# Second attention of a four-layer block: one pipeline over 32 heads with scores in both orientations

## The chip, the cores and the metric

The kernel runs on one core of a Trainium2 chip. The metric is the device time of one execution in microseconds, as the median over runs. The engines are named as the profile names them: PE (TensorE), DVE (VectorE), ACT (ScalarE), POOL (GpSimd) and SP (SyncE, which here only issues DMAs).

## The reference

A residual stream x of 2 x 512 tokens with 256 features goes through four layers, each behind a layer norm and each added to x: an attention with 16 heads of 128 features and a gate, a mixture of 64 experts, a second attention, and the same mixture again. Only the second attention is touched. It has 16 query heads and 4 key heads of 16 features:

```python
q = (x @ Wq + bq).reshape(b, t, H, D)
k = (x @ Wk + bk).reshape(b, t, HKV, D)
v = (x @ Wv + bv).reshape(b, t, HKV, D)
q = q * cos + rotate_half(q) * sin
k = k * cos + rotate_half(k) * sin
attn = jnp.einsum('bikgd,bjkd->bkgij', q.reshape(b, t, HKV, G, D), k) * D ** -0.5
attn = jnp.where(causal, attn, jnp.finfo(dt).min)
p = jax.nn.softmax(attn, axis=-1)
out = jnp.einsum('bkgij,bjkd->bikgd', p, v).reshape(b, t, H * D) @ Wo
```

with b = 2, t = 512, H = 16, HKV = 4, G = 4 and D = 16.

## The kernel before, in words

Each engine has its own program; semaphores pass work between them, and an engine runs its instructions in the order written. The order of the second attention is written out by hand, in the function `small_heads` of each engine. Tokens are tiled by 128, four tiles a batch; the causal half of a head's 512 x 512 scores is 10 blocks of 128 x 128, laid side by side as 1280 columns over three PSUM banks (columns of 512, 384, 256 and 128 for the four query tiles).

**Prologue, once a batch.** PE projects four tiles (line 1270). DVE adds the bias (L912). POOL multiplies by the cosine table (L489) and DVE by the sine table (L924); DVE adds (L932). To get fp32 accuracy from bf16 products, DVE splits each value into three bf16 parts (L937 to L943) and writes them eight times side by side (L953, L955), so that one product over 128 rows holds all pairs of parts. PE turns these rows (L1343, L1346) and ACT copies them out of PSUM (L647, L649).

**The loop over 16 heads, once a batch.** For head r PE computes the scores with queries on the partitions (L1294) and adds the causal mask (L1295). DVE takes the row maxima (L870). ACT computes the exponentials with the maximum as bias and sums the rows (L609). DVE takes the reciprocal of the sums (L882) and multiplies (L886). PE turns the 10 blocks of probabilities of the head before (L1316), ACT copies them out (L619), and after each four heads PE multiplies them with the values (L1306), four heads side by side on 32 partitions each. The sets of banks alternate from head to head, and PE writes scores into a set when ACT has copied the turned probabilities out of it.

**The end of a batch.** ACT copies the last values (L635), PE multiplies with Wo (L1323), DVE adds to x (L902) and takes the statistics for the next layer norm (L697 to L705), whose power POOL computes (L447); DVE applies it (L710). For the first batch this lies in the prologue of the second.

The layer behind it begins with that layer norm: its rows go to DRAM (SP, L426), its tokens are sorted to experts, and POOL gathers rows by an indirect DMA each (L514). The weights `w_down` are loaded once (L416) and used by both mixtures.

Of the kernel before, what the change touches and what calls it, by code (L numbers as in the profile page):

```python
# [7 lines left out]
F32 = mybir.dt.float32  # L8
BF16 = mybir.dt.bfloat16
# [4 lines left out]
ds = bass.ds  # L14
# [18 lines left out]
BCOLS = (BH + 2 * BKV) * BD  # L33
SPLITS = 8

# [21 lines left out]
def program(nc, t, out):  # L57
# [4 lines left out]
    with ExitStack() as ctx:  # L62
# [98 lines left out]
        bqs = sb("b_qs", [P, 2, BH, SPLITS, BD], BF16, low)  # L161
        bks = sb("b_ks", [P, 2, BKV, SPLITS, BD], BF16, low)
        bqT = sb("b_qT", [P, BH, S], BF16, low)
        bkT = sb("b_kT", [P, BKV, S], BF16, low)
        bv = sb("b_v", [P, ST, BKV, 32], F32, low)
        bvc = sb("b_vc", [P, ST, 32], F32, low)
        bp = sb("b_p", [P, 2, WIDE], F32, low)
        bpT = sb("b_pT", [P, 4, WIDE], F32, low)
        low.close()


        bflat = bpT[:].rearrange("p a b -> p (a b)")
        QW, KW = BH * BD, BKV * BD
        PAIR = 2 * (QW + KW)
        bt1, bt2, brot, br1 = [bflat[:, i * PAIR:(i + 1) * PAIR] for i in range(4)]
        bp1, bp2, bp3 = [bflat[:, 4 * PAIR + i * PAIR // 2:4 * PAIR + (i + 1) * PAIR // 2].bitcast(BF16) for i in range(3)]
        bqkv = bflat[:, 11 * PAIR // 2:11 * PAIR // 2 + ST * BCOLS].rearrange("p (n c) -> p n c", c=BCOLS)
        boT = xn[:].rearrange("p n d -> p (n d)").rearrange("p (k s) -> p k s", s=S)
        sb("low_area", [P, LOW])
        wd = sb("w_down", [P, E // 2, D])  # L180
        wsg = sb("w_sgate", [P, KT, SF])
# [14 lines left out]
        wob = sb("w_bo", [P, BKV, D])  # L196
        bb = sb("b_bias", [P, BCOLS], BF16)
        bcos = sb("b_cos", [P, ST, 2, BD])
        bsin = sb("b_sin", [P, ST, 2, BD])
# [95 lines left out]
        b_cosp = sem("b_cosp")  # L295
        b_sinp = sem("b_sinp")
        b_rot = sem("b_rot")
        b_step = sem("b_step")
        b_parts = sem("b_parts")
        b_v = sem("b_v")  # L300
        b_stack = sem("b_stack")
        b_turned = sem("b_turned")
        b_qkT = sem("b_qkT")
        b_s = sem("b_s")
        b_max = sem("b_max")
        b_exp = sem("b_exp")
        b_rinv = sem("b_rinv")
        b_norm = sem("b_norm")
        b_vc = sem("b_vc")
        b_pturned = sem("b_pturned")  # L310
        b_pT = sem("b_pT")
        b_pv = sem("b_pv")
        b_oT = sem("b_oT")
# [19 lines left out]
        def small_steps(eng, b, body):  # L333


            for u in range(6):
                body(b * BH + u, u)
            with eng.Fori(0, BKV - 2) as i:
                for c in range(4):
                    body(i * 4 + (b * BH + 6 + c), 6 + c, i)  # L340
            for u in range(BH - 2, BH + 2):
                body(b * BH + u, u)

        TURN_AT = (0, 4, 4, 4)
        SMALL_OUT = (0, 1, 4, 5)
        TURN_BANKS = ((2, 3, 7), (6, 0, 1))
# [11 lines left out]

        def bank_set(u):

            first = 4 * (u % 2)
            return ps[:, first:first + NB, :].rearrange("p a b -> p (a b)")

        def key_head(r, i):
            return r // 4 if i is None else i + r // 4
# [18 lines left out]
        def _(sp):  # L384
# [33 lines left out]
            for tile, name in ((bb, "b_bias"), (bcos, "b_cos"), (bsin, "b_sin")):  # L418
                sp.dma_start(tile[:], t[name]).then_inc(ld_b, 16)
# [11 lines left out]
            experts(0)  # L431
            experts(1)
# [7 lines left out]
        def _(pool):  # L440
# [36 lines left out]
            def small_heads():  # L477
                pool.memset(bv[:], 0.0).then_inc(bv_zero, 1)
                pool.wait_ge(ld_b, 3 * 16)
                for q in range(NT // 2):  # L480

                    pool.wait_ge(b_qkv, q + 1)
                    if q > 0:
                        pool.wait_ge(b_rot, q)
                    for n in range(2):
                        for c, (at, w) in enumerate(((0, QW), (QW, KW))):
                            heads = lambda v: v.rearrange("p (h d) -> p h d", d=BD)
                            tile = (q % 2) * 2 + n
                            pool.tensor_tensor(heads(bt1[:, 2 * at + n * w:2 * at + (n + 1) * w]), heads(bqkv[:, tile, at:at + w]),  # L489
                                               bcos[:, tile, c:c + 1].broadcast_to([P, w // BD, BD]), ALU.mult).then_inc(b_cosp, 1)  # L490
# [47 lines left out]
        def _(act):  # L538
            def xnT_copies(r):
                for c in range(NT // 2):  # L540
# [54 lines left out]
            def small_heads():  # L595
                xnT_copies(2)
                act.wait_ge(bv_zero, 1)

                def step(s, r, i=None):
                    kp = r % 2  # L600

                    def exponentials(bank):

                        if r >= 2 and bank == 0:
                            act.wait_ge(b_pturned, s - 1)
                        act.wait_ge(b_max, s * NB + bank + 1)
                        for i4 in IN_BANK[bank]:
                            at = SCORE_AT[i4]
                            op = nc.scalar.activation(bp[:, kp, at:at + (i4 + 1) * P], bank_set(r)[:, at:at + (i4 + 1) * P],  # L609
                                                      ACT.Exp, bias=negmax[:, kp, i4:i4 + 1],  # L610
                                                      accum_out=sums[:, kp, i4:i4 + 1])
                        op.then_inc(b_exp, 1)

                    def turned_copy(bank):

                        if bank == 0:
                            act.wait_ge(b_pturned, s)
                        cols = slice(bank * S, min((bank + 1) * S, WIDE))
                        nc.scalar.copy(bpT[:, (r - 1) % 4, cols], bank_set(r - 1)[:, cols]).then_inc(b_pT, 1)  # L619


                    early = 1 <= r < BH and not (r >= 5 and (r - 2) % 4 == 3)
                    for bank in range(NB):
                        if r < BH:
                            exponentials(bank)
                        if early and bank == 1:
                            turned_copy(0)
                    if 1 <= r <= BH:
                        for bank in range(1 if early else 0, NB):
                            turned_copy(bank)  # L630
                    if r >= 5 and (r - 2) % 4 == 3:
                        g = key_head(r - 5, i)
# [60 lines left out]
        def _(dve):  # L693
# [166 lines left out]
            def small_heads():  # L860
                dve.wait_ge(ld_b, 3 * 16)

                def step(s, r, i=None):
# [9 lines left out]
                    if r < BH:  # L873

                        kp = r % 2
                        if r >= 1 or b > 0:
                            dve.wait_ge(b_norm, s * ST)
# [658 lines left out]
```

## Time and profile before

| | before |
|---|---|
| median of 3 runs | 957.2 us (955.63 to 957.79) |
| profiled execution, span of its core | 956.4 us |
| PE, DVE, ACT, POOL busy | 78%, 66%, 40%, 27% of the span |

The profile shows one execution; the sums of the prediction are made against its span, and the run times of whole executions lie at most 1.4 us from it. Times in the rows are counted from the start of the span. Busy PE is not PE at its peak: matmuls overlap, so starts are compared and not durations.

### The profile page before, as it was taken

How to read it: one execution, taken by the hardware profiler on the slowest of the kernel's cores; microseconds unless marked ns; L12 is line 12 of the kernel's file. 1: busy time of each engine (PE TensorE's matmuls, PEld its weight loads, DVE VectorE, ACT ScalarE, POOL GpSimd, SP SyncE). 2: the span in 40 equal slices, each digit the busy share in tenths (PEclk: the TensorE clock that was granted, in tenths of full speed). 3: DMA queues.
4: the chain of work that ended last, by engine and by line, in shares of the span. 5: the costliest groups of instructions: out<-in, count | busy, mean ns of one | idle time of the engine just before them, and what ended most of it. 6: DMA issues, size and time to landing. Idle time of an engine off the chain costs nothing. (4 is left out here: it accounts for less than half of the span.)

```text
span 956.4 us, 13709 instructions
## 1 busy us (share of the span) xinstructions
PE 747.8 (78%) x4362; PEld 476.1 (50%) x4378; DVE 630.1 (66%) x1764; ACT 385.3 (40%) x1112; POOL 262.3 (27%) x271
## 2 busy tenths in 40 slices
PE   4689999999999998999877964366685666876970
PEld 2346555555665555778633542344454443633540
DVE  5768878888888785221595556677746784595643
ACT  1344545555455554210213200577715785222300
POOL 2523333333333330000236175200020000145175
PEclk9789999999999999999797985679985898996995
DMA  6000000000000000009703232000000000103343
GB/s 258 0 1 34 1 4 19 33 0 22 0 0 0 22 1 1 1 11 411 274 1 108 82 99 66 1 1 1 1 0 1 1 1 1 45 1 91 95 119 94
DMA packets 18387, 45.42 MB, mean 47 GB/s; under 512 B 4000, under 2 KB 12832, under 8 KB 17952
## 3 DMA queue, kind: packets, MB, share of 16 engines
q1 hardware_dynamic: 13440, 31.26, 8.9%
q0 software_dynamic: 4896, 13.51, 4.9%
q8 instruction: 28, 0.46, 0.2%
q14 instruction: 23, 0.19, 0.1%
HBM read 36.96 MB, written 7.34 MB: 46 GB/s over the span
## 5 line engine op out<-in xcount | busy, mean ns | idle before, releaser
L1123 PE MATMUL ps<-w_qkv_a,xnT 128*128 (+2 forms) x256 | 99.2, 516 | 11.2 <-ACT nq L556 10.5
L820 DVE TENSOR_REDUCE negmax<-ps 128x1 f32<-128x512 f32 (+3 forms) x128 | 57.0, 486 | 67.0 <-PE ps L1161 67.0
L591 ACT COPY pT<-ps 128x512 f32<-128x512 f32 (+1 forms) x96 | 43.2, 523 | 125.6 <-PE ps L1241 125.6
L1158 PE MATMUL ps<-kT,qT 128*128 128x512 f32 (+3 forms) x256 | 87.5, 464 | 1.0 <-DVE qT L789 1.0
L556 ACT ACTIVATE nq<-ps,hnm,hrs 128x128 f32<-128x128 f32 x160 | 59.4, 460 | 65.6 <-POOL hnm L467 65.6
L465 POOL TENSOR_TENSOR hrs<-hve,half 128x5 f32<-128x5 f32 x32 | 38.6, 1206 | 159.5 <-DVE hneg L804 159.4
L525 POOL DMA_INDIRECT xg<-y_rows,slot_of x64 | 64.8, 1012 | 57.6 <-DMA y_rows<-turn 37.7
L1173 PE MATMUL ps<-pT,vA 128*128 128x512 f32 (+3 forms) x256 | 75.9, 440 | 0.0
L870 DVE TENSOR_REDUCE negmax<-ps 128x1 f32<-128x512 f32 (+3 forms) x128 | 54.5, 482 | 31.5 <-PE ps L1295 31.5
L609 ACT ACTIVATE b_p<-ps,negmax 128x512 f32<-128x512 f32 (+3 forms) x128 | 67.0, 529 | 17.9 <-DVE negmax L870 17.4
L459 POOL TENSOR_TENSOR ma<-nq,rotA 128x512 f32<-128x512 f32 x32 | 54.0, 1687 | 65.5 <-ACT nq L556 65.5
L572 ACT ACTIVATE probs<-ps,negmax 128x512 f32<-128x512 f32 (+3 forms) x128 | 66.6, 559 | 9.8 <-DVE negmax L820 9.8
L447 POOL TENSOR_TENSOR ln_rs<-ln_ve,half 128x4 f32<-128x4 f32 x8 | 8.3, 1038 | 221.0 <-DVE ln_ve L705 221.0
L1075 DVE SCALAR_TENSOR_TENSOR x_res<-xg,share,x_res 128x256 f32<-128x256 f32 x64 | 31.2, 488 | 52.3 <-DMA xg<-y_rows,slot_of 50.6
L1123 PEld LDWEIGHTS ps<-w_qkv_a,xnT 128*128 128x128 f32 x256 | 47.0, 202 | 35.8 <-issue 21.5
L1173 PEld LDWEIGHTS ps<-pT,vA 128*128 128x128 f32 x256 | 46.2, 190 | 29.1 <-issue 15.3
L1254 PE MATMUL ps<-xnT,w_gate 128*128 128x512 f32 x128 | 60.2, 593 | 0.0
L1158 PEld LDWEIGHTS ps<-kT,qT 128*128 128x128 f32 x256 | 42.0, 195 | 34.9 <-issue 26.1
L1137 PE MATMUL ps<-w_o,oT 128*128 128x256 f32 x256 | 56.2, 379 | 0.8 <-DVE oT L844 0.8
L542 ACT COPY xnT<-ps 128x512 f32<-128x512 f32 x16 | 9.1, 587 | 111.0 <-PE ps L1100 110.8
L619 ACT COPY b_pT<-ps 128x512 f32<-128x512 f32 (+1 forms) x96 | 45.9, 530 | 19.3 <-PE ps L1316 19.3
L1316 PE MATMUL ps<-ident,b_p 128*128 128x128 f32 x320 | 47.3, 302 | 7.3 <-DVE b_p L886 7.3
(161 smaller groups left out, 1577.2 us busy)
## 6 DMA issues: line engine op xcount, KB each, us to landing
w_down<-in_w_down SPq DMA_DIRECT2D x1, 4096.0 KB, 14.9
y_rows<-turn SPq DMA_DIRECT2D x32, 128.0 KB
w_qkv_a<-in_w_qkv SPq DMA_DIRECT2D x4, 768.0 KB, 5.6
w_gate<-in_w_gate SPq DMA_DIRECT2D x4, 512.0 KB, 3.4
w_o<-in_w_o SPq DMA_DIRECT2D x1, 2048.0 KB, 12.6
xn_rows<-xn SPq DMA_DIRECT2D x2, 1024.0 KB, 10.2
x_res<-in_x SPq DMA_DIRECT2D x2, 512.0 KB, 6.1
xg<-y_rows,slot_of POOLq DMA_INDIRECT x64, 2.8
```

The costliest lines, as they stand in the source:

```text
L459: pool.tensor_tensor(ma[:, 0:REP], nq[:, 0:REP], rotA[:, 0, n:n + 1].broadcast_to([P, REP, HD]), ALU.mult).then_inc(rotA_done, 1)
L525: pool.indirect_dma_start(out=gath[:, n % 2, j], out_offset=None, in_=y_dram, in_offset=bass.IndirectOffsetOnAxis(ap=slot_of[:, j, n:n + 1 ...
L556: nc.scalar.activation(nq[:, h], src, ACT.Identity, bias=hnm[:, h:h + 1], scale=hrs[:, h:h + 1]).then_inc(norm_done, 1)
L572: op = nc.scalar.activation(probs[:, at:at + (i4 + 1) * P], wide[:, at:at + (i4 + 1) * P], ACT.Exp, bias=negmax[:, kp, i4:i4 + 1], accum_o ...
L609: op = nc.scalar.activation(bp[:, kp, at:at + (i4 + 1) * P], bank_set(r)[:, at:at + (i4 + 1) * P], ACT.Exp, bias=negmax[:, kp, i4:i4 + 1], ...
L820: op = dve.tensor_reduce(negmax[:, kp, i4:i4 + 1], wide[:, at:at + (i4 + 1) * P], AX, ALU.max, negate=True)
L870: op = dve.tensor_reduce(negmax[:, r % 2, i4:i4 + 1], banks[:, at:at + (i4 + 1) * P], AX, ALU.max, negate=True)
L1123: mm = pe.matmul(dst, xnT[:, k, col:col + P], w, start=(k == 0), stop=(k == KT - 1))
L1137: mm = pe.matmul(ps[:, OUT_BANK[n % len(OUT_BANK)], 0:D], oT[:, h, n // ST, (n % ST) * P:(n % ST + 1) * P], wo[:, h], start=(h == 0), stop ...
L1158: pe.matmul(wide[:, at:at + (i4 + 1) * P], qT[:, st, h, i4 * P:(i4 + 1) * P], kT[:, st, 0:(i4 + 1) * P], start=True, stop=False)
L1173: mm = pe.matmul(ps[:, 7, j * P:S], vA[:, st, j], pT[:, TURNED_AT[j]:TURNED_AT[j] + S - j * P], start=(j == 0), stop=(j == ST - 1))
L1254: mm = pe.matmul(ps[:, 2, :], wg[:, c, h * HD:(h + 1) * HD], xnT[:, c, st * S:(st + 1) * S], start=(c == 0), stop=(c == KT - 1))
```

## The change

One pipeline over all 32 heads of both batches (37 steps, not a loop but written out) takes the place of two loops of 16. Eight groups of four heads that share a key head are called quads below.

Step s computes, for head s, the scores with queries on the partitions, as before, and DVE takes their maxima. They are now needed only as numbers to subtract: DVE splits the negated maxima of a quad into three bf16 parts, PE turns them, ACT copies them out. For head s - 5 PE computes the scores a second time, with keys on the partitions, and a further product with a selection table (`pick`) adds the turned maxima. ACT's exponentials of these are the turned probabilities already, written into a ring of six heads; POOL sets the part above the diagonal to zero (`affine_select`, two a head). The value product takes them unnormalised, with a column of ones beside the values for the sums, two quads behind; ACT copies its result, PE turns it back, and DVE multiplies it by the reciprocal of the sums.

The projections of both batches come first; the bias is a product of a row of ones on PE. The rotation is done quad by quad, two quads ahead, on POOL (the first quad on DVE); ACT writes the first and second bf16 parts with their copies, POOL the third; PE turns them through bank 7 and DVE copies them out. The probabilities and turned maxima lie where `w_down` lies, so SP loads those weights again when the last value product is done, ahead of the second mixture's instructions. Output of the first batch (four steps, 29, 30, 31 and 33) lies inside the pipeline. The output weights lose their zero rows, so the product with Wo has half the instructions.

```diff
-        bqs = sb("b_qs", [P, 2, BH, SPLITS, BD], BF16, low)
...
-        bp = sb("b_p", [P, 2, WIDE], F32, low)
-        bpT = sb("b_pT", [P, 4, WIDE], F32, low)
+        bqkv = sb("b_qkv_rows", [P, B, BKV * (BREP + 1), ST, BD], F32, low)
+        bv = sb("b_v", [P, NT, BKV, 32], F32, low)
...
+        at_wd = wd[:].rearrange("p e d -> p (e d)")
+        bP = at_wd[:, 0:RING * WIDE].rearrange("p (r c) -> p r c", r=RING)
...
             experts(0)
+            sp.wait_ge(b_pv, QUADS)
+            sp.dma_start(wd[:], t["w_down"]).then_inc(ld_dn, 16)
             experts(1)
...
+                def third(Q):
+                    pool.wait_ge(b_r1, Q)
+                    pool.wait_ge(b_c2, 2 * (Q + 1))
...
+                def masked(u):
+                    for c, at in enumerate((0, TURNED_AT[3])):
+                        pool.wait_ge(b_exp, NB * u + 2 + c)
...
+                        pool.affine_select(v, v, [[0, 2], [1, P]], ALU.is_ge, 0.0, base=0, channel_multiplier=-1).then_inc(b_mask, 1)
...
+                for s in range(SMALL_HEADS + AGO):
+                    Q, h = s // BREP, s % BREP
+                    if s >= AGO:
+                        masked(s - AGO)
+                    if h == 0 and Q + 1 < QUADS:
+                        third(Q + 1)
+                    if Q + 2 < QUADS:
+                        if h == 0:
+                            by_sin(Q + 2, by_cos(Q + 2))
+                        if h == 1:
+                            rotated(Q + 2)
+                        if h == 2:
+                            rest(Q + 2)
...
+                def exponentials(u):
+                    if u >= RING:
+                        act.wait_ge(b_pv, (u - RING) // BREP + 1)
+                    for bank, (a, w) in enumerate(((0, S), (S, S), (2 * S, 2 * P))):
+                        act.wait_ge(b_ks, NB * u + bank + 1)
+                        nc.scalar.activation(bP[:, u % RING, a:a + w], wide[:, a:a + w], ACT.Exp, scale=SMALL_SCALE).then_inc(b_exp, 1)
...
+                for s in range(SMALL_HEADS + AGO):
+                    Q, h = s // BREP, s % BREP
+                    if s >= AGO:
+                        exponentials(s - AGO)
+                    if h == 0 and Q >= 1 and Q <= QUADS:
+                        act.wait_ge(b_mt, Q)
...
+                        nc.scalar.copy(bmxT[:, (Q - 1) % 2], ps[:, 7, 0:S // 2].bitcast(BF16)).then_inc(b_mxT, 1)
+                    if h == 2 and Q >= 2:
+                        heads_out(Q - 2)
+                    if h >= 2 and Q + 2 < QUADS:
+                        part(Q + 2, h - 2)
...
+                for s in range(SMALL_HEADS + AGO):
+                    Q, h = s // BREP, s % BREP
+                    if s < SMALL_HEADS:
+                        maxima(s)
+                    if h == 3 and Q < QUADS:
+                        split(Q)
+                    if h >= 1 and Q + 1 < QUADS:
+                        turned_out(Q + 1, h - 1, 7)
+                    if h == 0 and Q >= 3:
+                        normed(Q - 3)
+                    if s in OUT_STEPS[KT:]:
+                        add_small(0, OUT_STEPS.index(s) - KT, 7)
...
+                def query_scores(s, bank):
...
+                    if s >= 1:
+                        pe.wait_ge(b_max, NB * (s - 1) + bank + 1)
...
+                def key_scores(u, bank):
...
+                    if u >= 1:
+                        pe.wait_ge(b_exp, NB * (u - 1) + bank + 1)
...
+                    for j in ((0,), (1, 3), (2,))[bank]:
+                        to = wide[:, TURNED_AT[j]:TURNED_AT[j] + S - j * P]
+                        pe.matmul(to, bqkT[:, U % 3, BREP, j * P:(j + 1) * P], bqkT[:, U % 3, h, j * P:S], start=True, stop=False)
+                        mm = pe.matmul(to, pick[:, h], bmxT[:, U % 2, j * P:S], start=False, stop=True)
+                    mm.then_inc(b_ks, 1)
...
+                def turn_maxima(Q):
+                    pe.wait_ge(b_z, Q + 1)
...
+                        pe.wait_ge(b_qkT, 3 * (Q + 2))
...
+                def values(Q):
+                    b, g = Q // BKV, Q % BKV
+                    pe.wait_ge(b_mask, 2 * BREP * (Q + 1))
...
+                for s in range(SMALL_HEADS + AGO):
+                    Q, h = s // BREP, s % BREP
+                    for bank in range(NB):
+                        if s < SMALL_HEADS:
+                            query_scores(s, bank)
+                        if s >= AGO:
+                            key_scores(s - AGO, bank)
+                    if h == 0 and 1 <= Q <= QUADS:
+                        turn_maxima(Q - 1)
+                    if h >= 1 and Q + 1 < QUADS:
...
+                        turn_unit(Q + 1, h - 1, 7)
+                    if h == 1 and Q >= 2:
+                        values(Q - 2)
+                    if h == 3 and Q >= 2:
+                        heads_turned(Q - 2)
...
+                values(QUADS - 1)
+                heads_turned(QUADS - 1)
+                for k in range(KT):
+                    result_turned(1, k, 4 + k)
+                for c in range(2):
+                    out_small(1, c, c)
...
-                    pe.wait_ge(ld_dn, 16)
+                pe.wait_ge(ld_dn, 16 * (l + 1))
```

## Rows read from the trace of the kernel before

**Rows 1.** Windows: us, busy (instructions) of PE, PEld, DVE, ACT, POOL, clock, DMA, GB/s.

```profile
619.00:697.00 78.00, 51.21 (x381) 33.93 (x390) 56.54 (x180) 57.94 (x180) 0.00 (x0) 0.83 0.00 1
697.00:731.00 34.00, 23.00 (x160) 16.34 (x152) 18.59 (x45) 9.77 (x14) 6.72 (x9) 0.80 0.00 0
731.00:806.00 75.00, 46.78 (x377) 31.26 (x384) 56.51 (x180) 57.47 (x181) 0.00 (x0) 0.89 0.00 1
...
754.10:758.10 4.00, 4.00 (x34) 1.28 (x34) 2.86 (x11) 2.15 (x8) 0.00 (x0) 0.58 0.00 0
```

**Rows 2.** Timeline of DVE, two heads running: start, duration, line, operation.

```profile
656.39 1.68 DVE L870 TENSOR_REDUCE negmax<-ps 128x1 f32<-128x512 f32 x4
...
660.25 1.74 DVE L870 TENSOR_REDUCE negmax<-ps 128x1 f32<-128x512 f32 x4
```

**Rows 3.** Groups by line: multiplications, exponentials, the reading of their sums, copies of turned blocks.

```profile
L886 DVE TENSOR_SCALAR b_p<-b_p,rinv 128x512 f32<-128x512 f32 (+3 forms) x128 | 46.6, 385 | 3.6 <-DVE rinv L882 0.2
...
L609 ACT ACTIVATE b_p<-ps,negmax 128x512 f32<-128x512 f32 (+3 forms) x128 | 67.0, 529 | 17.9 <-DVE negmax L870 17.4
...
L609 ACT ACTIVATION_READ_ACCUMULATOR b_p<-ps,negmax 128x1 f32 x128 | 25.9, 203 | 0.0
...
L619 ACT COPY b_pT<-ps 128x512 f32<-128x512 f32 (+1 forms) x96 | 45.9, 530 | 19.3 <-PE ps L1316 19.3
```

**Rows 4.** Chain of waits: start, duration of value products, output products.

```profile
754.14 3.95 PE ps L1306 x32
...
773.28 2.34 PE ps L1306 x32
...
811.46 9.17 PE ps L1323 x32
```

**Rows 5.** Timeline of PE: turning of split rows; one head's scores, then transposes.

```profile
613.84 1.06 PE L1343 MATMUL ps<-identb,b_qs 128*128 128x128 bf16 x16
...
688.82 0.34 PE L1294 MATMUL ps<-b_kT,b_qT 128*128 128x384 bf16 x1 [0.50 <-ACT b_pT L619]
...
689.32 1.26 PE L1316 MATMUL ps<-ident,b_p 128*128 128x128 f32 x10
```

**Rows 6.** Groups by line and shape, ACT and DVE copies and additions.

```profile
L647 ACT COPY b_qT<-ps 128x1024 bf16<-128x1024 bf16 x16 | 15.5, 1028 | 24.8 <-PE ps L1346 24.8
...
L641 ACT COPY b_v<-b_pT 128x128 f32<-128x128 f32 x4 | 1.1, 304 | 6.2 <-DVE b_pT L912 6.2
...
L912 DVE TENSOR_TENSOR b_pT<-ps,b_bias 128x768 f32<-128x768 f32 x4 | 3.8, 954 | 12.7 <-PE ps L1270 12.7
...
L932 DVE TENSOR_TENSOR b_pT<-b_pT 128x640 f32<-128x640 f32 x4 | 3.3, 825 | 0.4
```

**Rows 7.** Groups by line and shape, POOL.

```profile
L465 POOL TENSOR_TENSOR hrs<-hve,half 128x5 f32<-128x5 f32 x32 | 38.6, 1206 | 159.5 <-DVE hneg L804 159.4
...
L489 POOL TENSOR_TENSOR b_pT<-b_pT,b_cos 128x256 f32<-128x256 f32 x8 | 6.9, 868 | 106.6 <-DVE b_pT L912 102.6 <-DVE b_pT L932 4.0
...
L471 POOL TENSOR_TENSOR gate<-sinf,nvec 128x512 f32<-128x512 f32 x1 | 1.3, 1312 | 0.0
...
L478 POOL MEMSET b_v<- 128x512 f32 x1 | 0.5, 516 | 0.0
```

**Rows 8.** Timeline, edges: projection, first scores, the last layer norm.

```profile
589.75 7.34 PE L1270 MATMUL ps<-w_bqkv,xnT 128*128 128x384 f32 x16 [0.68 <-ACT xnT L542]
...
619.24 0.31 PE L1295 MATMUL ps<-maskb,identb 128*128 128x128 bf16 x1 [4.11 <-ACT b_kT L649]
...
822.28 2.68 DVE L710 TENSOR_SCALAR xn<-x_res,ln_mv,ln_rs 128x256 f32<-128x256 f32 x8 [0.26 <-issue]
```

**Rows 9.** DMA issues, KB, us to landing; POOL timeline, last layer's first gather.

```profile
w_down<-in_w_down SPq DMA_DIRECT2D x1, 4096.0 KB, 14.9
...
xn_rows<-xn SPq DMA_DIRECT2D x2, 1024.0 KB, 10.2
...
866.24 1.09 POOL L514 DMA_INDIRECT xg<-xn_rows,token_of  x1 [8.39 <-DVE token_of L1020]
```

More of the change, by code:

```diff
@@ L32 @@
 BH, BKV, BD = 16, 4, 16
-BCOLS = (BH + 2 * BKV) * BD
+BREP = BH // BKV
+BG = (BREP + 1) * BD
+QK = BKV * BG
+BCOLS = QK + BKV * BD
 SPLITS = 8
+QUADS = B * BKV
+AGO = 5
+RING = 6
+SMALL_SCALE = BD ** -0.5
 E, TOPK, F, CAP, SF = 64, 4, 64, 32, 512
@@ L331, in steps, with parts_of @@
                 body(s, s)
[L333 to L342, printed above, removed]
+        SMALL_HEADS = QUADS * BREP
+        OUT_STEPS = (29, 30, 31, 33)
+        small = ps[:, 0:NB, :].rearrange("p a b -> p (a b)")
+        heads20 = lambda v: v.rearrange("p (h d) -> p h d", d=BD)
+        NQ = BREP * ST
+        def parts_of(slot):
+            v = stack[:, slot].rearrange("p h n c d -> p (h n) c d")
+            return v[:, 0:NQ], v[:, NQ:]
         TURN_AT = (0, 4, 4, 4)
-        SMALL_OUT = (0, 1, 4, 5)
-        TURN_BANKS = ((2, 3, 7), (6, 0, 1))
         EARLY = 6
@@ L477, in small_heads @@
             def small_heads():
[L478 to L490, printed above, removed]
+                pool.wait_ge(x_added, 2 * NT)
@@ L538, in _, with xnT_copies @@
         def _(act):
-            def xnT_copies(r):
-                for c in range(NT // 2):
+            def xnT_copies(r, some=range(NT // 2)):
+                for c in some:
                     act.wait_ge(xn_turned, r * NT + 2 * c + 2)
@@ L595, in small_heads @@
             def small_heads():
[L596 to L632, printed above, removed]
-                        act.wait_ge(b_pv, g + (b * BKV + 1))
-                        dst = boT[:, g] if i is None else boT[:, ds(g, 1)].rearrange("p a b -> p (a b)")
-                        nc.scalar.copy(dst, ps[:, 3, :]).then_inc(b_oT, 1)
@@ new lines, in add_small @@
+                def add_small(b, c, bank):
+                    dve.wait_ge(b_wo, b * 2 + c + 1)
+                    at = b * ST + 2 * c
+                    dve.tensor_tensor(x[:, at:at + 2], x[:, at:at + 2], ps[:, bank, :].rearrange("p (n d) -> p n d", n=2),
+                                      ALU.add).then_inc(x_added, 2)
+                    for n in range(at, at + 2):
+                        ln_tile(3, n)
+                for unit in range(3):
+                    turned_out(0, unit, unit)
@@ L1354, in experts @@
+                values(QUADS - 1)
+                heads_turned(QUADS - 1)
+                for k in range(KT):
+                    result_turned(1, k, 4 + k)
+                for c in range(2):
+                    out_small(1, c, c)
             def experts(l):
```

521 lines of the change are left out of this document (304 added, 217 removed).

## The prediction, made before the changed kernel ran

> **What bounds the kernel now.** I read the stage sums first, then the groups of one head, then the chain of waits and the timeline at the stage's two edges. The second attention holds the stretch from about 590 to 822 us. Inside its two loops of 16 heads no engine is full: in 78 and 75 us DVE is busy 57, ACT 58, PE 51 and 47, POOL not at all [rows 1], and the 34 us between the loops have PE busy 23 and DVE 19 [rows 1]. What turns the loop is a circle of four hand-overs per head. DVE begins the maxima of one head 3.86 us after those of the head before [rows 2]; the four maxima take 1.68 to 1.74 of that, four multiplications by the reciprocal 46.6/32 = 1.46 us [rows 3], and the rest are the reciprocals and waits. ACT does four exponentials, 67.0/32 = 2.09 us, the reading of their sums (25.9 us in all, 0.81 a head), and three copies of the turned probabilities, 45.9/32 = 1.43 us [rows 3]. PE turns the probabilities in 1.26 us [rows 5].
>
> **What the change takes away, per head:** ten fp32 transposes on PE, their three copies and the sum readings on ACT, the reciprocals and multiplications on DVE. It also takes away the drain and the second prologue between the batches: the 34 us between the loops, of which the one pipeline keeps only the work.
>
> **What it adds, priced by group of four heads** (a "quad"; eight of them, values following two quads behind).
>
> PE. At the upper of its two levels (2.4 GHz), 384+128+256 score columns with 3 x 128 mask columns go from 688.82 to 689.32 [rows 5]: 0.50 us for 1152, 0.434 ns a column. One head's query scores are 1280+512 columns, 0.78 us; its key scores, with the product that subtracts the maxima, 2560 columns, 1.11 us. Turning the split rows: 16 bf16 transposes take 1.06 us [rows 5], so 20 take 1.3 and the four of the maxima 0.27. The value product of four heads keeps its size: 2.34 us at one place, 3.95 at another [rows 4], where the granted clock was 0.58 [rows 1]; I take 2.34, since PE will idle less. Turning the result back: 4 fp32 transposes at 0.126 [rows 5], 0.5. Sum: 4 x 0.78 + 4 x 1.11 + 1.3 + 0.27 + 2.34 + 0.5 = 12.0 us.
>
> DVE. Maxima 4 x 1.71 = 6.8. Copies of the turned rows from PSUM: 768 elements took 0.954 us [rows 6]; one of 512 and two of 1024 are at that rate 0.64 and 2 x 1.27, so 3.2. The split of the maxima is four tiny instructions in a chain, an estimate of 0.9; the normalisation behind the product 0.6. Sum 11.5.
>
> ACT. Exponentials have the widths of today's three copies and lose bias and sum reading: 1.43 to 2.09 a head; I take 1.6, near the copies, so 6.4. Splitting copies of 768 and 192 elements, twice: from 1028 ns for 1024 and 304 for 128 [rows 6] they are 0.82 and 0.36, so 2.4. Two copies of 512, 1.2. Sum 10.
>
> POOL, idle today. Per quad four rotation instructions of 320 elements, one of 512, one of 128: today 256 elements take 0.868 us, 512 without company 1.312 [rows 7], so about 1.0, 1.5 and 0.5, 6.0 together. Then eight selections (the causal mask) of 256 elements. No row shows a selection. Below it lies the memset, 0.516 for 512 elements, so 0.3; beside it the product of two tensors, 0.87 for 256. I take 0.6, between, as it reads one tensor. Sum 8 x 0.6 + 6.0 = 10.8.
>
> So four engines come out between 10 and 12 us a quad, and the loop is decided by who waits. I walked one quad through the written order. PE waits in two places. (a) At the second head it needs the third part of the next quad's rows; POOL makes that behind the selections of the head whose key scores PE gave a step earlier: 0.4 exponential + 0.6 selection + 2.0 third part + 0.3 hand-overs = 3.3 us, against 0.27 + 0.78 + 1.11 = 2.2 of PE work: 1.1 us. Queued behind that wait on PE are the value product and the next head's scores, and DVE waits for those. (b) Behind the fourth head DVE still has maxima, split and the last 1024-element copy before PE may reuse bank 7; by the same walk 0.7 us. ACT's wait for the turned maxima, once a quad with the next exponentials queued behind, ends within that. A quad then takes 12.0 + 1.1 + 0.7 = 13.8 us. The bounds: 12.0 with no wait; and 15.1, if DVE stays at the busy share it has in today's loops (57 of 75, [rows 1]): 11.5/0.76.
>
> **The edges.** Project starts at 589.75 as now [rows 8] and gets a bias product on PE (8 x 384 columns, 1.3 us) in place of DVE's bias addition. Then the rotation of the first quad alone instead of two tiles of all heads: copy 0.7, POOL 1.0, add 0.47 (640 elements take 0.825, [rows 6]), split copies 1.2, rest 0.5, ACT's xnT copies 1.2, split copies 1.2, third part 1.0 from 598 on: 605. PE projects the second batch from 603 to about 610.5 before it turns that quad, and with 0.4 + 0.64 + 1.3 the first scores come at 613; today 619.24 [rows 8]. Quad 0 waits for the second quad's rows, which POOL finishes at about 619: 14 us. Quad 1 has no values: 12. Six quads at 13.8: 82.8. The five steps behind the last queries are exponentials at 1.8 each and one value product partly seen: 10. That is 613 + 14 + 12 + 83 + 10 = 732. The tail: selection 1.2, values 3.4 (between the two rows), copy 0.7, transposes 0.6, normalisation 0.9, result turned and copied 1.8, half of today's 9.17 us of output products [rows 4] 4.6, additions and statistics 3.2: 16. The last layer norm starts at 748, today at 822.28 [rows 8]: 74 us earlier.
>
> **What the change costs at nothing.** The weights overwritten by probabilities are loaded again, 14.9 us [rows 9], issued at about 736 on SP; the normalised rows queue behind that load on SP (10.2 us by the other row [rows 9]) and land before 765. The first gather that reads them comes today 44 us after the layer norm's start [rows 9], so at 792: 27 us of cover. Without cover at most 14.9 us. POOL's memsets and ACT's value copies lie beside PE's projection.
>
> Sum: the profiled span 956.4 minus 74 is 882; the median of the runs is 0.8 above that span, so **883 us**.
>
> **Rivals.** *PE at its lower clock for half the pipeline.* The two loops were granted 0.83 and 0.89 on average [rows 1], and a value product at 0.58 costs 3.95 instead of 2.34 [rows 1, 4]. A pipeline with short waits may stay there; at a granted 0.75, half of the time at each level, PE's 12.0 become 16.0, and with wait (b) 16.7 a quad: 2.9 x 7 = 20 more, 903. For it: some clock loss in every stage of this kernel; against: PE's share of work in a quad rises from 65% to over 85%.
>
> *POOL becomes the bound, and the kernel slower.* If a selection costs by element in software, 64 of them are in line on POOL and each value product waits for eight. Rows show that POOL can do so: a power of 5 elements takes 1206 ns [rows 7]. Selections begin at about 627 and, with six quads' rotations at 6 us between them, must be over 16 us before 822: 822 - 16 - 627 - 36 = 143 us for 64, 2.2 us each. From there on the change loses; at 2.7 the last layer norm starts at 627 + 173 + 36 + 16 = 852, 30 later than today: 987. The GPSIMD Engine Reference of the Trainium skill (section 3.1) puts data-dependent branching at about 12 cycles an element at 1.2 GHz, for 256 elements an estimate of 2.6 us, while its section 7 has a compare and select body at 1.03 cycles, an estimate of 0.2 us. No run so far shows which it is. By the second figure the sum would stay as it is.
>
> *No waits at all:* 12.0 a quad and a short start, 7 x 1.8 + 4 = 17 less, 866.
>
> **Chances.** Forecast with its neighbours from no wait to 15.1 a quad (866 to 893): 0.74. Lower clock (894 to 915): 0.18. POOL bound and slower: 0.06. No difference by an accident of several: 0.02. The range 864 to 908 takes in the first case and the nearer part of the second, past its middle. Runs of before lie within 2.2 us, so 0.2% is what can be told from no change: faster 0.92, same 0.02, slower 0.06.
>
> **What would show it.** The second attention's first scores at about 613 and its last layer norm at about 748; windows over the middle quads with PE busy above 85% and a clock above 0.9, DVE above 80%; selections at 0.3 to 0.9 us; PE's waits before the first turn of a quad on POOL, and before the turn of the maxima on DVE; the first gather of the last expert layer no nearer to the layer norm's start. It is wrong if a middle quad takes over 16 us, if the selections take over 1.5 us, or if the last expert layer grows.

## The result, and the profile after

The changed kernel takes 872.6 us (median of 4 runs, 871.95 to 873.47) against 957.5 of the kernel before on the same chip (955.63 to 958.74): a ratio of 0.9095, interval 0.9055 to 0.9134. The profiled execution took 873.1 as a whole; from its first to its last instruction it has a span of 871.4. The prediction was 883.0, range 864 to 908.

The page of the changed kernel first: its span and the busy time of each engine.

```profile
span 871.4 us, 13116 instructions
...
PE 724.8 (83%) x4352; PEld 457.5 (53%) x4370; DVE 566.1 (65%) x1541; ACT 324.7 (37%) x880; POOL 310.3 (36%) x364
```

Then the windows over two middle quads, with the columns of [rows 1]: us, busy time (instructions) of PE, PEld, DVE, ACT and POOL, granted clock, DMA share, GB/s.

```profile
644.80:657.20 12.40, 11.63 (x123) 7.68 (x124) 9.73 (x27) 8.44 (x19) 7.83 (x14) 1.00 0.00 1
...
657.20:669.60 12.40, 11.63 (x124) 7.69 (x124) 9.73 (x26) 8.44 (x19) 7.83 (x14) 1.00 0.01 3
```

In [rows 1] no engine was full and the clock stood at 0.80 to 0.89. Here PE is busy for 94% of the time, at a granted clock of 1.00, and the other three have room (DVE 78%, where the prediction expected over 80%). The length of a quad is read from DVE's timeline (start, duration, engine, line, operation, what it waited for), by the last three rows of maxima, those of a quad's third head. PE computes that head's scores behind the value product, so DVE waits for them in every middle quad:

```profile
613.69 3.27 DVE L987 TENSOR_REDUCE b_neg<-ps 128x1 f32<-128x512 f32 x8
...
623.32 3.35 DVE L987 TENSOR_REDUCE b_neg<-ps 128x1 f32<-128x512 f32 x8
...
632.79 3.36 DVE L987 TENSOR_REDUCE b_neg<-ps 128x1 f32<-128x512 f32 x8
...
638.87 1.85 DVE L987 TENSOR_REDUCE b_neg<-ps 128x1 f32<-128x512 f32 x4 [2.25 <-PE ps L1410]
...
651.29 1.85 DVE L987 TENSOR_REDUCE b_neg<-ps 128x1 f32<-128x512 f32 x4 [2.25 <-PE ps L1410]
...
663.71 1.85 DVE L987 TENSOR_REDUCE b_neg<-ps 128x1 f32<-128x512 f32 x4 [2.24 <-PE ps L1410]
...
732.68 2.84 DVE L806 TENSOR_SCALAR xn<-x_res,ln_mv,ln_rs 128x256 f32<-128x256 f32 x8
```

The first maxima come at 613.69. The first two quads take 9.6 and 9.5 us (613.69, 623.32, 632.79), each middle quad 12.42 (638.87, 651.29, 663.71). The last layer norm starts at 732.68, against 822.28 [rows 8]: 89.6 earlier. Of that the span shows 85.0, so the last expert layer has grown, from 134.1 us (822.28 to 956.4) to 138.7.

The groups whose prices the prediction had to guess (line, engine, operation, shapes, count, busy us, mean ns of one, idle time before them):

```profile
L539 POOL TENSOR_SCALAR_AFFINE_SELECT w_down<-w_down 128x256 f32<-128x256 f32 x64 | 24.6, 408 | 42.8 <-ACT w_down L718 42.2
...
L1013 DVE COPY b_qkT<-ps 128x1024 bf16<-128x1024 bf16 x16 | 10.9, 685 | 1.1 <-PE ps L1381 1.1
...
L1013 DVE COPY b_qkT<-ps 128x512 bf16<-128x512 bf16 x8 | 3.4, 425 | 7.2 <-PE ps L1381 7.2
```

A selection takes 0.41 us, below the 0.6 taken and inside its bounds. The copy of 1024 turned elements takes 0.685, about half of the 1.27 worked out from 768 elements in 0.954 [rows 6]. That row is an fp32 addition (L912), not a copy of bf16. The kernel before has a copy by DVE from PSUM, of 256 fp32 elements:

```profile
L1037 DVE COPY turn<-ps 128x256 f32<-128x256 f32 x32 | 13.6, 423 | 3.2 <-PE ps L1434 0.6 <-DMA y_rows<-turn 0.2
```

The changed kernel copies 512 bf16 elements, the same number of bytes, in 0.425.

PE's timeline shows where it waits in a middle quad, and POOL's the third part that the prediction expected to be late:

```profile
658.15 0.22 PE L1410 MATMUL ps<-maskb,identb 128*128 128x128 bf16 x1
658.93 0.39 PE L1425 MATMUL ps<-b_qkT 128*128 128x512 bf16 x1 [0.56 <-ACT w_down L738]
...
660.41 0.27 PE L1426 MATMUL ps<-w_down,b_pick 128*128 128x256 bf16 x1
660.61 0.38 PE L1381 MATMUL ps<-identb,b_stack 128*128 128x128 bf16 x4
```

```profile
658.19 0.77 POOL L539 TENSOR_SCALAR_AFFINE_SELECT w_down<-w_down 128x256 f32<-128x256 f32 x2 [1.54 <-ACT w_down L718]
658.92 1.16 POOL L527 TENSOR_TENSOR b_stack<-b_t,b_stack 128x512 bf16<-128x512 f32 x1
660.04 0.43 POOL L529 TENSOR_TENSOR b_stack<-b_t,b_stack 128x128 bf16<-128x128 f32 x1
```

POOL ends at 660.47 and PE's turn begins at 660.61, 0.20 behind a product of 256 columns that the next one otherwise follows after 0.11: wait (a) is 0.09 instead of 1.1. PE's one listed wait is for ACT's copy of the turned maxima, 0.56, behind ACT's exponentials.

Where the last layer grew is told by the windows on either side of the last layer norm, after and (last line) before, and by PE's router product, after and before:

```profile
716.68:732.68 16.00, 10.42 (x79) 6.54 (x78) 5.06 (x21) 5.00 (x11) 3.30 (x7) 1.00 0.57 229
732.68:744.68 12.00, 10.86 (x49) 9.67 (x50) 3.06 (x10) 2.34 (x4) 1.26 (x1) 0.57 0.37 132
```

```profile
822.28:834.28 12.00, 10.86 (x59) 7.38 (x60) 6.94 (x33) 4.60 (x7) 0.83 (x1) 1.00 0.27 89
```

```profile
737.25 7.09 PE L1524 MATMUL ps<-w_router,xnT 128*128 128x64 f32 x32 [0.68 <-ACT xnT L610]
```

```profile
826.13 3.79 PE L1363 MATMUL ps<-w_router,xnT 128*128 128x64 f32 x32 [0.68 <-ACT xnT L542]
```

The same 32 products take 7.09 us in place of 3.79, at a granted 0.57, near the lower level of 1.2 GHz, in place of 1.00. Everything up to the first gather stands behind them: it comes 48.6 after the layer norm's start, in the rows before 44.0 [rows 8, 9]. From the gather to the end both kernels take 90.2.

```profile
781.24 1.10 POOL L582 DMA_INDIRECT xg<-xn_rows,token_of  x1 [8.41 <-DVE token_of L1118]
```

### The profile page after: what moved, and what is told of

It reads as the page before. It is cut to its first block, busy times and chain, and to the rows that moved or that the text cites. A ratio compares the mean times of both kernels' runs of the same rounds, so it can differ in the third digit from the quotient of the medians.

```text
span 871.4 us, 13116 instructions
## 1 busy us (share of the span) xinstructions
PE 724.8 (83%) x4352; PEld 457.5 (53%) x4370; DVE 566.1 (65%) x1541; ACT 324.7 (37%) x880; POOL 310.3 (36%) x364
## 4 chain that ended last, share of the span: by engine, by line
PE 33%; DVE 25%; ACT 17%; POOL 10%; issue 10%; DMA 4%; POOLq 0%; DVEq 0%; SPq 0%; ACTq 0%
PE ps L1235 6%; ACT probs L640 5%; ACT nq L624 5%; POOL xg L593 4%; POOL hrs L476 4%; DVE prod L1111 3%; DVE probs L930 3%; ACT w_down L718 3%; DVE hst L874 2%; PE ps L1580 2%; PE ps L1448 2%; PE ps L1256 2%; DVE qT L885 2%; DVE oT L940 2%; PE ps L1595 2%
## 5 line engine op out<-in xcount | busy, mean ns | idle before, releaser
L916 DVE TENSOR_REDUCE negmax<-ps 128x1 f32<-128x512 f32 (+3 forms) x128 | 57.0, 486 | 67.0 <-PE ps L1259 67.0
L1256 PE MATMUL ps<-kT,qT 128*128 128x512 f32 (+3 forms) x256 | 87.5, 464 | 1.0 <-DVE qT L885 1.0
L987 DVE TENSOR_REDUCE b_neg<-ps 128x1 f32<-128x512 f32 (+3 forms) x128 | 54.3, 480 | 15.0 <-PE ps L1410 14.5
L1271 PEld LDWEIGHTS ps<-pT,vA 128*128 128x128 f32 x256 | 46.2, 190 | 29.1 <-issue 15.3
L718 ACT ACTIVATE w_down<-ps 128x512 f32<-128x512 f32 (+1 forms) x96 | 46.1, 532 | 29.7 <-PE ps L1426 28.3
L1235 PEld LDWEIGHTS ps<-w_o,oT 128*128 128x128 f32 x256 | 48.3, 190 | 7.8 <-DVE oT L940 1.0
L1609 PE MATMUL ps<-w_sdown,hsh 128*128 128x256 f32 x128 | 34.0, 432 | 10.4 <-DVE hsh L1182 5.8
```

The costliest lines, as they stand in the source:

```text
L718: nc.scalar.activation(bP[:, u % RING, a:a + w], wide[:, a:a + w], ACT.Exp, scale=SMALL_SCALE).then_inc(b_exp, 1)
L916: op = dve.tensor_reduce(negmax[:, kp, i4:i4 + 1], wide[:, at:at + (i4 + 1) * P], AX, ALU.max, negate=True)
L987: op = dve.tensor_reduce(bneg[:, Q % 2, i4, h:h + 1], small[:, at:at + (i4 + 1) * P], AX, ALU.max, negate=True)
L1235: mm = pe.matmul(ps[:, OUT_BANK[n % len(OUT_BANK)], 0:D], oT[:, h, n // ST, (n % ST) * P:(n % ST + 1) * P], wo[:, h], start=(h == 0), stop ...
L1256: pe.matmul(wide[:, at:at + (i4 + 1) * P], qT[:, st, h, i4 * P:(i4 + 1) * P], kT[:, st, 0:(i4 + 1) * P], start=True, stop=False)
L1271: mm = pe.matmul(ps[:, 7, j * P:S], vA[:, st, j], pT[:, TURNED_AT[j]:TURNED_AT[j] + S - j * P], start=(j == 0), stop=(j == ST - 1))
```

## The experiments

Twelve kernels, all variants of the changed one. The part ahead of the first scores is the same in all of them, yet those come anywhere from 613.1 to 616.2, so medians within 2 us of each other say little. The table therefore divides each profiled span: first maxima to last layer norm (the pipeline), one middle quad, and layer norm to end (the last layer). Of the last layer it also gives the part up to the first gather, with the granted clock of its first 12 us. The rest of that layer, from the gather to the end, takes 87.5 to 91.1 us in these profiles and 90.2 in the kernel before, and does not follow that clock; why it varies was not tried.

| kernel | pipeline | middle quad | last layer | up to its first gather | clock there | span | median |
|---|---|---|---|---|---|---|---|
| changed kernel | 118.99 | 12.42 | 138.7 | 48.6 | 0.57 | 871.4 | 872.6 |
| mask_off | 117.89 | 12.15 | 136.3 | 46.2 | 0.76 | 868.8 | 870.0 |
| columns_more | 123.81 | 13.11 | 133.5 | 44.8 | 0.86 | 873.3 | 875.9 |
| select_twice | 127.47 | 13.36 | 135.8 | 44.8 | 0.86 | 878.2 | 878.7 |
| maxima_more | 121.97 | 12.42 | 137.1 | 48.7 | 0.59 | 873.8 | 875.5 |
| no_reload | 118.99 | 12.42 | 138.6 | 48.6 | 0.57 | 870.7 | 872.6 |
| warm_tail | 118.97 | 12.42 | 132.4 | 44.1 | 1.00 | 866.4 | 868.1 |
| off_warm | 117.93 | 12.16 | 132.7 | 44.1 | 1.00 | 864.7 | 866.7 |
| off_warm_qfirst | 118.16 | 12.15 | 133.1 | 44.2 | 1.00 | 864.7 | 866.5 |
| keys_on_pool | 118.99 | 12.42 | 136.1 | 48.5 | 0.57 | 869.4 | 872.4 |
| off_warm_keys | 116.31 | 11.80 | 132.0 | 44.1 | 1.00 | 863.3 | 865.1 |
| keys_third_first | 118.56 | 12.33 | 136.8 | 48.8 | 0.59 | 869.9 | 872.0 |
| off_warm_keys_third | 116.96 | 11.74 | 133.4 | 44.1 | 1.00 | 866.5 | 867.0 |

**What sets a middle quad.** Four kernels load or unload one engine each.

PE, 128 products fewer (the mask in the first scores, from which only the number to subtract is taken):

```diff
-                                  bqkT[:, Q % 3, BREP, 0:(i4 + 1) * P], start=True, stop=False)
-                        mm = pe.matmul(small[:, at + i4 * P:at + (i4 + 1) * P], identb[:], maskb[:], start=False, stop=True)
+                                       bqkT[:, Q % 3, BREP, 0:(i4 + 1) * P], start=True, stop=True)
```

> Leaves out the causal mask in the first scores, so that the maxima are taken over whole diagonal blocks; PE has 4 products of 128 columns less per head, 0.21 us, 0.86 a quad. Theory A (PE's own work sets a middle quad, 12.4 us): a middle quad falls to 11.6 us, and the time by 5 to 7 us, to 866 to 868. Theory B (the chain from scores to maxima to copies of DVE sets it): 12.4 stays, 872 to 873. Theory C (POOL's third part, which came 0.15 us ahead of PE's need, is nearly as long): some of it is lost to a new wait on POOL, a quad 11.7 to 11.9, time 868 to 870.

PE, 128 products more:

```diff
+                        pe.matmul(small[:, at:at + P], identb[:], maskb[:], start=True, stop=True)
                         pe.matmul(small[:, at:at + (i4 + 1) * P], bqkT[:, Q % 3, h, i4 * P:(i4 + 1) * P],
```

> PE gets 4 further products of 128 columns per head, written ahead of the scores into the same place and overwritten by them: 0.21 us a head. Theory A: a middle quad 13.3 us, time 878 to 880. Theory B: PE's addition lies beside DVE's maxima, under 1 us in all, 872 to 874. Theory C: no different from A, since POOL then has more room.

POOL, each selection made twice:

```diff
                         pool.affine_select(v, v, [[0, 2], [1, P]], ALU.is_ge, 0.0, base=0, channel_multiplier=-1).then_inc(b_mask, 1)
+                        pool.wait_ge(b_mask, 4 * u + 2 * c + 1)
+                        pool.affine_select(v, v, [[0, 2], [1, P]], ALU.is_ge, 0.0, base=0, channel_multiplier=-1).then_inc(b_mask, 1)
```

> POOL does each selection twice, with a wait between: 0.38 to 0.5 us for each of 64, 3 to 4 us a quad, which brings POOL to about 11.5 of 12.4 us busy. Theories A and B: POOL still has room, a quad 12.4, time 872 to 874. Theory C: the third part, behind two selections, comes 0.8 to 1.0 us later and had 0.15 us to spare, so PE waits 0.7 us at the second head of a quad: 13.1 a quad, time 877 to 879.

DVE, one more maximum of 256 elements a head:

```diff
+                            if i4 == 1:
+                                op = dve.tensor_reduce(extra[:, s:s + 1], small[:, at:at + (i4 + 1) * P], AX, ALU.max, negate=True)
```

> DVE takes the maxima of one tile of 256 columns a second time into a spare column: 0.41 us a head, 1.6 a quad; DVE goes from 9.7 to 11.4 of 12.4 us. Theory A: hidden, at most 0.3 us a quad, but the first two quads (9.5 us, DVE at 9.2) grow by 1.6 each: 875 to 878. Theory B: every quad grows by 1.6, 13 us in all, 885.

Sixteen products of 128 columns a quad are 0.89 us at the prediction's 0.434 ns a column. Adding them costs 0.69 a quad (12.42 to 13.11); taking them away gives 0.27, to 12.15, which none of the three theories had (11.6, 12.4, 11.7 to 11.9). A PE that does nothing but issue would show 0.89 both ways: it is the fullest engine, with slack of its own. The medians, 875.9 and 870.0, tell less, as they hold the last layer: of the 2.6 us that mask_off's profile is shorter, its pipeline gave 1.1 and the higher clock ahead of the first gather 2.4 (its first scores came 0.9 later). PE's timeline of mask_off shows what took the rest of the quad:

```profile
658.82 0.27 PE L1425 MATMUL ps<-w_down,b_pick 128*128 128x256 bf16 x1
659.12 0.38 PE L1437 MATMUL ps<-identb,b_z 128*128 128x128 bf16 x4
659.63 0.39 PE L1408 MATMUL ps<-b_qkT 128*128 128x512 bf16 x1
660.55 0.39 PE L1424 MATMUL ps<-b_qkT 128*128 128x512 bf16 x1 [0.52 <-ACT w_down L738]
...
661.86 0.27 PE L1425 MATMUL ps<-w_down,b_pick 128*128 128x256 bf16 x1
662.23 0.39 PE L1381 MATMUL ps<-identb,b_stack 128*128 128x128 bf16 x4
```

The four turns of the maxima now begin 0.30 behind the last scores instead of 0.11 (DVE's last copy ends at 658.98), the next head's scores come 0.51 behind them instead of 0.22 (DVE's maxima), the wait for ACT is still 0.52, and the turn of the next rows comes 0.37 behind the last scores instead of 0.20 (POOL's third part). The three gaps that grew sum to 0.65, what remained of the 0.89. Three engines are late one behind the other, each by some tenths.

select_twice gave the clearest answer for the theory that wait (a) lies just under the surface. Its quad is 13.36, above the theory's 13.1. That the median of 878.7 lies in the theory's 877 to 879 is partly luck: the pipeline is 8.5 us longer, and up to the first gather the last layer is 3.8 shorter, at a clock of 0.86. Its list of PE's waits over four quads (engine, line, releaser, us in total, times, longest) has a new entry:

```profile
PE ps L1383 <- POOL b_stack L529: 3.5, 4, 0.9
PE ps L1427 <- ACT w_down L740: 2.3, 4, 0.6
```

Two selections ahead of the third part, 0.77 us, cost 0.94 a quad, with PE waiting 0.87 for the third part: the predicted wait, at the predicted place. POOL is busy 7.8 of 12.4 and yet has nothing to spare there.

maxima_more has quads of 12.42 like the changed kernel: 1.2 us more on DVE a quad (10.96 busy instead of 9.76) cost nothing there. Its pipeline is 3.0 longer, as the first two quads took 28.2 up to the third head of quad 2 (614.75 to 642.91) and not 25.2 (613.69 to 638.87). In those 28.2 DVE is busy for 25.3 and PE for 22.7: DVE is the fullest engine only while PE has no value products yet. Part of the 3.0 is PE's clock: PE waited 2.07 us for DVE's copy, and in the 4 us from 626 on it was granted 0.57, where the changed kernel has 1.00.

**The last layer.** First, the load of `w_down` left out (the second expert layer then reads what lies there):

```diff
-            sp.wait_ge(b_pv, QUADS)
-            sp.dma_start(wd[:], t["w_down"]).then_inc(ld_dn, 16)
```

> Leaves out the second load of w_down, so the second mixture multiplies with what lies in its place. Theory D (the slow routing product of the last layer, 7.1 us against 3.8 before, comes from PE's clock, which fell because PE idles in the shortened tail): routing product still about 7 us, time 871 to 873. Theory E (the 4 MB load beside it slows it, or delays the rows): routing product back at 3.8 us, time 868 to 869.

Second, 19 products of 512 columns whose results nobody reads, between PE's steps behind the last head (4 before the value product, 2 and 3 around its transposes, 2 and 8 around the output products):

```diff
+                        pe.matmul(ps[:, 2, :], identb[:], pick[:].rearrange("p h c -> p (h c)"), start=True, stop=True)
```

> PE fills its waits behind the last scores with 19 products of 512 columns (0.21 us each at the upper clock) into a free bank. Theory D: the granted clock in the 12 us behind the last layer norm rises from 0.56 to over 0.9 and the routing product falls to 3.8 us: 3 us gained, less what the filling delays, at most 1: 869 to 871. Theory E: no gain, 872 to 874.

The windows of the 16 us ahead of the layer norm and of the 12 us behind it, of no_reload (first fence) and of warm_tail:

```profile
716.10:732.10 16.00, 10.43 (x79) 6.56 (x78) 5.06 (x21) 5.00 (x11) 3.29 (x7) 1.00 0.00 0
732.10:744.10 12.00, 10.84 (x49) 9.66 (x50) 3.07 (x10) 2.35 (x4) 1.26 (x1) 0.57 0.26 89
```

```profile
717.99:733.99 16.00, 14.63 (x98) 8.26 (x97) 5.06 (x21) 5.00 (x11) 3.29 (x7) 1.00 0.57 229
733.99:745.99 12.00, 10.81 (x59) 7.22 (x60) 6.87 (x32) 4.45 (x7) 1.25 (x1) 1.00 0.37 132
```

Without the load the DMA share ahead of the layer norm falls from 0.57 to 0.00 and the times do not move: the clock is 0.57 again, the first gather comes 48.6 behind the layer norm as before, and the median is 872.6. With PE kept at work (14.63 of 16 us instead of 10.42) the load stays, the clock is 1.00, the router product takes 3.79 and the first gather comes after 44.1, with the pipeline unchanged at 118.97. The growth was the clock; the cover for the load holds. The edit's worth is these 4.4 us: the last layer as a whole is 6.3 shorter (132.4), but 1.9 of that lie behind the gather, in the part that varies by itself. The medians differ by 4.5.

Over all kernels the time up to the first gather follows the clock: 48.5 to 48.8 us at 0.57 to 0.59, 46.2 at 0.76, 44.8 at 0.86, 44.1 to 44.2 at 1.00. Windows of 4 us behind the layer norm show why it is not the same in all kernels without the products (changed kernel, mask_off, columns_more):

```profile
732.68:736.68 4.00, 3.43 (x16) 2.34 (x16) 2.76 (x9) 1.82 (x4) 1.26 (x1) 0.71 0.36 149
736.68:740.68 4.00, 3.43 (x16) 3.43 (x17) 0.00 (x0) 0.52 (x1) 0.00 (x0) 0.50 0.73 244
740.68:744.68 4.00, 4.00 (x19) 3.90 (x19) 0.30 (x1) 0.00 (x0) 0.00 (x0) 0.50 0.02 4
```

```profile
732.52:736.52 4.00, 2.82 (x16) 1.61 (x16) 2.77 (x9) 2.34 (x4) 1.26 (x1) 1.00 0.36 149
736.52:740.52 4.00, 3.99 (x28) 3.99 (x29) 0.00 (x0) 0.00 (x0) 0.00 (x0) 0.78 0.75 249
```

```profile
739.77:743.77 4.00, 3.49 (x16) 3.21 (x16) 2.77 (x9) 1.77 (x4) 1.26 (x1) 0.57 0.36 149
743.77:747.77 4.00, 3.37 (x30) 3.37 (x31) 0.00 (x0) 0.58 (x1) 0.00 (x0) 1.00 0.75 249
```

The clock falls to the lower level in all eight of them, and in none of the five with the products. What differs is the moment. In the changed kernel the whole router product (from 737.25) lies at the lower level, in mask_off its second half, and in columns_more and select_twice the clock is back before it begins.

> Mask left out of the first scores, and the tail filled. If both act on their own: 5 to 7 and 2 to 3 us, 863 to 866. If theory E holds: 866 to 868.

> As the one before, and at the second head of a quad PE computes all three banks of the new scores ahead of the older head's second scores, which wait 0.56 us for the turned maxima. If that wait can be filled: 0.3 us a quad, 2 us in all less than the one before. If DVE's maxima come too late for the earlier scores: no difference, or up to 2 us more, because the exponentials start later.

off_warm joins the two edits: both gains add up in the profile (quads of 12.16, a last layer of 132.7), and the median of 866.7 is a little above 863 to 866. off_warm_qfirst also gives all first scores of a quad's second head ahead of its key scores, so that PE has work while ACT copies the turned maxima. Quads stay at 12.15. PE's wait for that copy, 0.5 a quad in off_warm, is gone from its list, and two others stand in its place:

```profile
PE ps L1408 <- DVE b_neg L987: 1.1, 4, 0.3
PE ps L1381 <- POOL b_stack L529: 0.9, 4, 0.2
```

The early scores wait for DVE's maxima, which is the expectation's second case, and the turn of the rows for POOL's third part.

**What a shorter ACT and a shorter POOL give.** The copies of 192 elements go from ACT to POOL, from the third quad on:

```diff
+                def keys_part(Q, c):
+                    pool.wait_ge((b_rot, b_r1)[c], Q)
...
+                    pool.tensor_copy(parts_of(Q % 2)[1][:, :, c::3], src[:, NQ:].unsqueeze(2).broadcast_to([P, ST, 3, BD])).then_inc((b_c1, b_c2)[c], 1)
...
-                    nc.scalar.copy(k[:, :, c::3], src[:, NQ:].unsqueeze(2).broadcast_to([P, ST, 3, BD])).then_inc(done, 1)
+                    if Q < 2:
+                        nc.scalar.copy(k[:, :, c::3], src[:, NQ:].unsqueeze(2).broadcast_to([P, ST, 3, BD])).then_inc(done, 1)
```

> The twelve short copies of the key rows (192 elements, 0.37 to 0.40 us on ACT, two a quad from the third quad on) go to POOL, into stretches where POOL waits. Theory F: a middle quad is a circle of an unbroken stretch of ACT (7.15 us, from the first exponentials behind the value product to the copy of the turned maxima) and an unbroken stretch of PE (5.27 us, from the key scores behind that copy to the first key scores behind the next value product); 0.5 us less on ACT lets the copy start as soon as PE has turned the maxima, 0.2 to 0.3 earlier: quads of 12.1 to 12.2 instead of 12.42, and a time of 871 to 871.5 instead of 872.6. Theory G: PE's wait for that copy only shows where PE has slack, and the quad is set by DVE's stream or by POOL's third part (0.15 us to spare): quads of 12.4, or 12.5 to 12.8 because POOL has 0.8 more to do.

> The same move on top of off_warm, whose quads take 12.16. Theory F: 0.3 a quad less, 11.85, and 864.5 to 865.5 instead of 866.7. Theory G: quads of 12.1 to 12.3 and 866 to 867.

Alone the move gave nothing: quads of 12.42, and the median of 872.4 is theory G's. PE's wait for ACT's copy fell from 0.56 to 0.36, but the scores ahead of it came 0.41 behind the turn of the maxima instead of 0.22: what ACT gave, DVE's maxima took. On top of off_warm it gave 0.36 a quad, from 12.16 to 11.80, and 865.1, theory F's numbers. With fewer columns on PE, ACT's stretch decides; with them, it does not. The rest of theory F, that the two stretches alone close the circle of the changed kernel, falls with the first run.

Then the third part ahead of that step's selections on POOL:

```diff
+                    if h == 0 and Q + 1 < QUADS:
+                        third(Q + 1)
                     if s >= AGO:
                         masked(s - AGO)
-                    if h == 0 and Q + 1 < QUADS:
-                        third(Q + 1)
```

> keys_on_pool, and POOL makes the third part of the next quad's rows ahead of the two selections of that step, not behind them. Theory H: two circles of nearly one length turn the quad. One goes from PE's key scores through the exponentials, the two selections and the third part on POOL back to PE's turn at the second head (PE's gap before that turn is 0.09 to 0.10 us in every kernel with quads of 12.42, and under 0.03 where PE got more columns); the other is the unbroken stretch of ACT. keys_on_pool loosened the second alone, so nothing came of it; with the third part ahead the first is loose too: quads of 12.1 to 12.3, and 870.5 to 871.5. Theory I: PE's own stream is 12.42 long: quads of 12.4, 872 to 872.5.

> The same order on POOL on top of off_warm_keys, whose quads take 11.80 and where PE waits 0.24 before that turn. Theory H: quads of 11.55 to 11.7, 863.5 to 864.5. Theory I: 11.8 and 865.1.

Theory H named the right gap and asked too much of it; the median of 872.0 is theory I's. PE's gap of 0.09 ahead of the turn is gone and the quad is 0.09 shorter, 12.33: POOL's third part was on the path by just that much. The quad then stands by PE's stream and its wait for ACT. On top of off_warm_keys 0.06 came of it, 11.74. PE's gap of 0.24 ahead of the turn of the rows is gone, but the gap ahead of the turn of the maxima grew from 0.24 to 0.41 and is now a listed wait on DVE's copy in every quad, wait (b) (PE's waits over four quads):

```profile
PE ps L1447 <- DVE b_qkT L1023: 1.0, 4, 0.2
PE ps L1434 <- ACT w_down L748: 0.7, 4, 0.2
```

Its median of 867.0, above off_warm_keys, holds first scores 1.2 us later and a last layer 1.4 longer in the profile, so it does not speak against the order itself; its pipeline is longer too, by 0.65, since PE waits 0.8 more for that copy ahead of the middle quads. The best version measured is off_warm_keys, 865.1 us, 0.9007 of the kernel before (0.8987 to 0.9027).

## Why the prediction was right, and where its terms were off

The mechanism was right: the hand-overs per head are gone, PE sets the time, and it does so at the upper clock. The forecast was 883 and the span says what its terms were worth:

- **First scores:** 613 predicted, 613.69 measured.
- **Quads 0 and 1:** 14 and 12 predicted, 9.6 and 9.5 measured, 6.9 less. Quad 0 was to wait for the second quad's rows until about 619; POOL ended them at 617.2, and PE waited 1.57 there once. Quad 1, without value product and result, is 9.2 on PE by the prediction's own terms (12.0 less 2.34 and 0.5); of the other 2.8, taken for waits, 0.3 came.
- **Middle quads:** 13.8 predicted, 12.42 measured, 8.3 less for six. PE's 12.0 was nearly right (11.63 busy); the sums of the other three were too high (DVE 9.7 instead of 11.5, ACT 8.4 instead of 10, POOL 7.8 instead of 10.8). Both waits were over-priced. For (b), 0.7, PE does not wait on DVE at all in these quads: the turn of the maxima follows 0.11 behind the last scores. The three copies of turned rows, priced by the fp32 addition, take 1.8 and not 3.2, which brings DVE's 11.5 to 10.1. For (a), 1.1, PE's gap is 0.09. Its chain from the last key scores to the turn of the rows took 2.90 (657.71 to 660.61) and not 3.3, as a selection is 0.41 and not 0.6 and the third part 1.55 and not 2.0. PE's work beside it took 2.25, as predicted (2.2), so that a wait of 0.65 would be left. But in the same stretch PE waits 0.56 for ACT's copy of the turned maxima, and by this sum that wait covers all of (a) but 0.09. The prediction let ACT's wait end within (b) and did not see that it would shorten (a).
- **Behind the last queries:** 10 and 16 predicted; counted from 707.3 (632.79 and six quads of 12.42) to 732.68 it is 25.4.
- **Last layer:** predicted unchanged, measured 4.6 longer. Of the three signs that the prediction had named as speaking against it, this one came. The last layer was taken as independent of the stage ahead of it, and it ran its first 12 us at a granted 0.57. Its rival of a lower clock was sought inside the pipeline, where it did not come, and not behind it.

Sum: 882 less 6.9, 8.3 and 0.6, plus 0.7 at the start and 4.6 at the end, is 871.5; the span is 871.4. So the size of the gain was missed by errors of one sign in the waits, with one of the other sign in a part that was taken as unchanged. No run takes the change itself apart, so how much of the 85.0 us comes from the one pipeline and how much from the second scores is not shown.

The price of the copy could have been had without a run. The Trainium skill, VectorE: DVE Perf Modes, in "Why PSUM operands drop a tier", says that an operand in PSUM caps fp32 at the plain rate but lets bf16 go at twice that. The rows agree: DVE copies 512 bf16 elements from PSUM in 0.425 us and 256 fp32 elements in 0.423. With that factor of two the fp32 copy in the kernel before would have priced the turned rows.

The POOL rival fell. Of the two figures of the Trainium skill, GPSIMD Engine Reference, the one for a compare and select body (section 7, an estimate of 0.2 us) is far nearer to the measured 0.41 than the one for branching code (section 3.1, an estimate of 2.6 us). But select_twice shows that POOL would have become a bound long before 2.2 us a selection: with two selections of 0.41 in place of each it already costs 0.94 a quad.

Two things stay open. Why the clock falls at another moment behind the layer norm from kernel to kernel is not known: columns_more has the same 10.42 us of PE work in the 16 us ahead of it as the changed kernel, at the same 1.00, and its router product took 3.79 and not 7.09. And why the pipelines of kernels with equal quads differ by some tenths was not tried.

## What to carry to other kernels

Price a copy by its type as well as by its width, and take the row of the same type and memory. An engine that is busy 63% can still be a bound: where its work stands between two steps of the fullest engine, every tenth counts, and then relieving one engine alone brings little (0.27 and 0.00 a quad), two together 0.62. And look at what the shortened stage leaves to the next one: a stage that ends in short dependent steps can leave the next one to run at TensorE's lower clock, and 19 products that nobody reads, which cost nothing in the pipeline, gave back 4.4 us.

## What the runs showed of the hardware

With the products that nobody reads, the last layer reached its first gather in 44.1 us, as in the kernel before (44.0), with the clock at 1.00 behind the layer norm; without them it took 44.8 to 48.8. Not expected was that the same PE work ahead of the layer norm can end in router products of 7.09, 5.06 or 3.79 us: the clock fell each time, but the product lay wholly, partly or not at all in the stretch at the lower level.
